# Second and third bf16 parts of the keys and queries computed on VectorE instead of GpSimd, with other program times for some steps

### What is the reference?

```python
x = x + _L0_xattn_ref(_layernorm(x, axis=-1), ctx_1024, ctx_1024, L0_xattn_Wq, ...)
x = x + _L0_ffn_ref(_layernorm(x, axis=-1), L0_ffn_weight)
x = x + _L1_xattn_ref(_layernorm(x, axis=-1), ctx_1024, ctx_1024, L1_xattn_Wq, ...)
x = x + _L1_ffn_ref(_layernorm(x, axis=-1), L1_ffn_gate_w, ...)      # 16 routed experts, top 2, and 2 shared
x = x + _L2_xattn_ref(ctx_1024, _layernorm(x, axis=-1), mask_BxSxS2_ik0, L2_xattn_Wq, ...)
x = x + _L2_ffn_ref(_layernorm(x, axis=-1), L2_ffn_w_gate, ...)      # quantised, inner size 1024
x = x + _L3_xattn_ref(_layernorm(x, axis=-1), ctx_1024, ctx_1024)
x = x + _L3_ffn_ref(_layernorm(x, axis=-1), L3_ffn_qweights, ...)    # 3 quantised blocks with LoRA

# every attention, in its core (q and k projected first in layers 0 to 2):
scores = jnp.einsum('bhsd,bhtd->bhst', qh, kh) * scale
scores = jnp.where(mask, -jnp.inf, scores)
probs = jax.nn.softmax(scores, axis=-1)
out = jnp.einsum('bhst,bhtd->bhsd', probs, vh)
```

### What was edited?

The cast to the middle part and the subtraction that gives the low part move from GpSimd's list to VectorE's, right behind the subtraction that makes the rest. VectorE now waits for its own result before each of the two. Beside that, some program times are other ones, which alters the order in which steps stand in the lists of the engines; the first of each pair of times is that of the kernel before.

```diff
--- before.py
+++ after.py
@@ -140,7 +140,7 @@
     t = START[L, b] + (hg * HPG + HPG - 1 - LEAD[L // 2]) * T / H
     yield t + (3.4 if L < 2 else 5.4)
     part.turn_max(L, b, hg)
-    yield t + (4.0 if L < 2 else 6.6)
+    yield t + (4.2 if L < 2 else 6.4)
     part.rows(L, b, hg)
 
 
@@ -165,7 +165,7 @@
     part.k_out(L, b)
     yield j + 2.8
     part.k_hi(L, b)
-    yield j + 2.0
+    yield j + 3.6
     part.k_rest(L, b)
 
 
@@ -174,11 +174,11 @@
     j = START[L, b] - time_of(L)
     yield j + 5.0
     part.q_out(L, b)
-    yield j + 6.4
+    yield j + 7.2
     part.q_hi(L, b)
     yield j + 8.0
     part.q_rest(L, b)
-    yield j + 8.2
+    yield j + 9.4
     part.v_out(L, b)
     yield j + 11.8
     part.v_take(L, b)
@@ -186,7 +186,7 @@
 
 def norm(part, p, b, t):
 
-    wait = (3.4, 5.8, 6.8) if p[1] in "01" else (5.0, 6.6, 7.6)
+    wait = (3.4, 5.8, 6.8) if p[1] in "01" else (4.0, 6.6, 7.6)
     yield t
     part.ln(p, b)
     yield t + wait[0]
@@ -222,7 +222,7 @@
 
 def project(part, L, b):
     t = START[L, b] + time_of(L) + 6.2
-    wait = (1.0, 6.6, 5.0) if L < 2 else (1.4, 3.2, 2.0)
+    wait = (1.4, 2.6, 5.0) if L < 2 else (1.4, 3.6, 6.0)
     yield t
     part.project_in(L, b)
     yield t + wait[0]
@@ -240,7 +240,7 @@
     yield from norm(part, "l0f", b, t)
     yield t + NORM[0]
     part.ffn0(b)
-    yield t + NORM[0] + 0.8
+    yield t + NORM[0] + 2.4
     part.ffn0_add(b)
     yield from norm(part, "l1a", b, t + NORM[0] + 3.2)
     yield from stacks(part, 1, b)
@@ -289,7 +289,7 @@
     part.shared_mult(E, b)
     yield s + 4.6
     part.shared_tanh(E + 1, b)
-    yield s + 3.8
+    yield s + 5.4
     part.shared_mult(E + 1, b)
     yield s + 7.2
     part.shared_down(b)
@@ -374,20 +374,20 @@
         part.raw_load(c)
         yield 98.0 + 12.0 * c
         part.raw_sum(c)
-    yield 175.2
+    yield 172.0
     part.raw_scale()
     for c in range(6):
         t = ROUND_AT[c // 4] + 9.0 * (c % 4)
-        yield t - 10.8
+        yield t - 6.0
         part.round_load(c)
         yield t
         part.raw_round(c)
     yield LOW_AT
     part.low_load()
     for n in range(2 * NBLK):
-        yield LORA_AT + 13.4 * n
+        yield LORA_AT + 7.0 * n
         part.lora_load(n)
-        yield LORA_AT + 10.8 + 11.8 * n
+        yield LORA_AT + 6.0 + 7.0 * n
         part.lora(n)
 
 
@@ -399,7 +399,7 @@
 def masks_second(part, b):
 
     j, T = START[2, b], TIME[1]
-    t = 50.0 + 20.0 * b if b < 2 else START[2, b - 2] + T + 0.0
+    t = 50.0 + 20.0 * b if b < 2 else START[2, b - 2] + T + 2.0
     if b > 4:
         t = max(j - 1.65 * T, t, LORA_AT + 60.0)
     yield t - 10.0
@@ -439,15 +439,15 @@
     part.token_turn("k", b)
     yield j + 1.8
     part.token_hi("k", b)
-    yield j + 4.6
+    yield j + 4.0
     part.token_rest("k", b)
-    yield j + 6.0
+    yield j + 5.4
     part.token_turn("q", b)
-    yield j + 7.2
+    yield j + 6.6
     part.token_hi("q", b)
-    yield j + 9.4
+    yield j + 8.8
     part.token_rest("q", b)
-    yield j + 12.0
+    yield j + 11.4
     part.value_scale(b)
 
 
@@ -459,7 +459,7 @@
     part.ln("l2f", b)
     yield t + 4.0
     part.apply("l2f", b)
-    yield t + 6.2
+    yield t + 6.4
     part.quantise(b)
     yield t + 11.4
     part.quantised(b)
@@ -497,7 +497,7 @@
     part.k_rest(3, b)
     yield max(k + 4.6, t + 6.6)
     part.turn("l3a", b)
-    yield max(k + 5.8, t + 7.4)
+    yield max(k + 5.8, t + 7.6)
     part.q_hi(3, b)
     yield max(k + 7.2, t + 9.0)
     part.q_rest(3, b)
@@ -510,7 +510,7 @@
     t = START[3, b] + TIME[1] + 7.2
     yield from norm(part, "l3f", b, t)
     for n in range(NBLK):
-        s = t + NORM[1] + 23.8 * n
+        s = t + NORM[1] + 24.0 * n
         yield s
         part.block_in(n, b)
         yield s + 2.4
@@ -1384,6 +1384,7 @@
                 if L == 2 or key is None:
                     V.tensor_tensor(rest, rest if L == 2 else ctx_t[:, b % 4, :, :], hi, ALU.subtract).then_inc(
                         *part_rest.step((what, L, b)))
+                    dve.wait_ge(*part_rest.at((what, L, b)))
                 else:
                     t = tile_of(key).rearrange("p (k t) -> p k t", t=S)
                     if L == 1:
@@ -1392,6 +1393,10 @@
                     else:
                         done = V.tensor_tensor(rest, t, hi, ALU.subtract)
                     done.then_inc(*tile_drained(key))
+                    wait_drained(dve, key)
+                V.tensor_copy(parts[:, 1, n, :, :], rest).then_inc(*part_mid.step((what, L, b)))
+                dve.wait_ge(*part_mid.at((what, L, b)))
+                V.tensor_tensor(parts[:, 2, n, :, :], rest, parts[:, 1, n, :, :], ALU.subtract).then_inc(*part_lo.step((what, L, b)))
 
             def add(key, b, out, base):
                 wait_filled(dve, key)
@@ -1774,27 +1779,6 @@
                     *ln_shift.step((p, b)))
 
             class Part(Idle):
-                def split_low(what, L, b):
-
-                    n = PART[what]
-                    rest = qf[:, n, :, :]
-                    if L == 2 or split_source(what, L, b) is None:
-                        pool.wait_ge(*part_rest.at((what, L, b)))
-                    else:
-                        wait_drained(pool, split_source(what, L, b))
-                    G.tensor_copy(parts[:, 1, n, :, :], rest).then_inc(*part_mid.step((what, L, b)))
-                    pool.wait_ge(*part_mid.at((what, L, b)))
-                    G.tensor_tensor(parts[:, 2, n, :, :], rest, parts[:, 1, n, :, :], ALU.subtract).then_inc(*part_lo.step((what, L, b)))
-
-                def k_rest(L, b):
-                    Part.split_low("k", L, b)
-
-                def q_rest(L, b):
-                    Part.split_low("q", L, b)
-
-                def token_rest(what, b):
-                    Part.split_low(what, 2, b)
-
                 def constants():
                     for name, out, value in (("ident_b", ident_b[:, :], 0.0), ("ds", diag_s[:, :, :, :], 0.0),
                                              ("dt", diag_t[:, :, :, :], 0.0), ("v", v[:, :, :, :, :], 0.0), ("ones", ones[:, :], 1.0), ("wanted", wanted[:, :, :, TOP_K:8], -1.0), ("before", before[:, :], 1.0),
```

### What does the profiler show before the change?

How to read it: one execution, slowest core, us unless ns; L and a number is a source line. 1 busy time by engine, 2 the same in 40 slices (tenths; PEclk the granted TensorE clock), 3 DMA queues, 4 the chain that set the end, 5 groups by cost and what they waited for, 6 DMA issues and landing times.

```text
span 1467.2 us, 25075 instructions
## 1 busy us (share of the span) xinstructions
PE 1202.2 (82%) x8608; PEld 852.6 (58%) x8662; DVE 925.6 (63%) x2497; ACT 829.6 (57%) x1554; POOL 540.5 (37%) x1073
## 2 busy tenths in 40 slices
PE   5988989887898979778898977778888777777765
PEld 3666767665776757556676644455555444454453
DVE  2666655655554558666576778958779585865521
ACT  4665555444555435543565655577676766757651
POOL 4222253555433364655433261232333222213231
PEclk8999999999999989998999988989999898977876
DMA  5654422224665343311766542201212111111000
GB/s 158 196 195 128 145 73 58 58 73 123 181 185 157 106 122 87 101 51 47 203 195 184 151 149 71 81 24 39 62 44 80 44 51 31 57 30 43 8 8 15
DMA packets 98204, 139.96 MB, mean 95 GB/s; under 512 B 12320, under 2 KB 79520, under 8 KB 98080
## 3 DMA queue, kind: packets, MB, share of 16 engines
q1 hardware_dynamic: 90048, 105.58, 24.1%
q0 software_dynamic: 8032, 32.78, 7.7%
HBM read 65.43 MB, written 22.54 MB: 60 GB/s over the span
## 4 chain that ended last, share of the span: by engine, by line
PE 46%; DVE 20%; ACT 14%; POOL 9%; issue 8%; DMA 1%; another core or an unknown queue 1%; SPq 0%; ACTq 0%; DVEq 0%; POOLq 0%
PE ps L881 13%; PE ps L999 4%; PE ps L1089 4%; PE ps L924 3%; DVE neg_max L1484 3%; PE ps L903 3%; PE ps L873 3%; DVE bn L1368 3%; PE ps L889 3%; ACT xn L1221 2%; PE ps L1055 2%; ACT q_st L1276 2%; ACT probs L1264 2%; POOL rstd L1770 2%; PE ps L1009 2%
## 5 line engine op out<-in xcount | busy, mean ns | idle before, releaser
L1264 ACT ACTIVATE probs<-ps 128x384 f32<-128x384 f32 (+1 forms) x512 | 274.4, 542 | 232.6 <-PE ps L927 85.2
L1484 DVE TENSOR_REDUCE neg_max<-ps 128x2 f32<-128x512 f32 x256 | 173.6, 682 | 145.1 <-PE ps L903 83.6
L1767 POOL TENSOR_SCALAR var_eps<-mv 128x2 f32<-128x2 f32 x112 | 26.4, 236 | 530.4 <-DVE mv L1371 528.6
L903 PE MATMUL ps<-k_st,q_st 96*128 96x256 bf16 (+1 forms) x1024 | 192.9, 271 | 29.4 <-DMA q_st<-parts 11.0
L1481 DVE TENSOR_REDUCE tri<-ps 128x3 f32<-128x384 f32 x256 | 139.9, 551 | 121.4 <-PE ps L906 105.8
L924 PE MATMUL ps<-q_st,k_st 104*128 104x256 bf16 (+1 forms) x1024 | 193.6, 272 | 8.3 <-ACT probs L1264 4.3
L999 PE MATMUL ps<-probs,v 128*32 128x256 f32 (+1 forms) x2048 | 137.1, 389 | 31.1 <-ACT probs L1264 30.5
L1276 ACT ACTIVATE q_st<-ps 8x1024 bf16<-8x1024 f32 x128 | 130.1, 1016 | 23.3 <-PE ps L981 16.3
L903 PEld LDWEIGHTS ps<-k_st,q_st 96*128 96x128 bf16 x1024 | 102.0, 103 | 65.3 <-issue 19.4
L924 PEld LDWEIGHTS ps<-q_st,k_st 104*128 104x128 bf16 x1024 | 96.2, 103 | 65.6 <-issue 25.7
L999 PEld LDWEIGHTS ps<-probs,v 128*32 128x32 f32 x2048 | 57.9, 115 | 93.6 <-issue 74.1
(11 more groups left out here) (253 smaller groups left out, 2658.7 us busy)
## 6 DMA issues: line engine op xcount, KB each, us to landing
k_st<-parts SPq DMA_DIRECT2D x192, 128.0 KB
q_st<-parts SPq DMA_DIRECT2D x192, 128.0 KB
x_rows<-wo SPq DMA_DIRECT2D x10, 768.0 KB, 6.2
ctx_t<-in_ctx_t SPq DMA_DIRECT2D x16, 256.0 KB, 3.6
ring<-x_rows SPq DMA_DIRECT2D x31, 128.0 KB
y_rows<-ring SPq DMA_DIRECT2D x31, 128.0 KB
xn_t<-x_rows SPq DMA_DIRECT2D x31, 128.0 KB
y_rows<-vec SPq DMA_DIRECT2D x31, 128.0 KB
```

Of the source, the lines that this page charges most:

```text
L903: last = mm(t[:, c0:c0 + n], head(q_st, r, h, KROWS, j * P, P), head(k_st, r, h, KROWS, 0, n), start=j == 0 or L == 3, stop=L == 3, skip_g ...
L1264: nc.scalar.activation(probs[:, (hg % 2) * HPG + h4, 0:width], tile_of(key)[:, 0:width], ACT.Exp, scale=SCALE).then_inc(*tile_drained(key))
L1484: V.tensor_reduce(neg_max[:, hg, h4, :], tile_of(key).rearrange("p (j t) -> p j t", j=SJ), AX.X, ALU.max, negate=True).then_inc(*tile_drai ...
```

### What were the times without the change?

| | before |
|---|---|
| median of 3 runs | 1468.98 us |
| lowest, highest | 1468.73, 1473.79 us |
| the profiled execution, and its span | 1468.98 us, 1467.2 us |
| TensorE matmul busy | 1202.2 us (82%) |
| VectorE busy | 925.6 us (63%), 2497 instructions |
| ScalarE busy | 829.6 us (57%) |
| GpSimd busy | 540.5 us (37%), 1073 instructions |
| mean granted clock of TensorE | 0.906 of full speed |

### What happened to the run time?

The changed kernel takes 1484.12 us (median of 7 runs, 1474.34 to 1488.35), the kernel before beside it 1472.32 us. The two medians would give 1.0080; the median of all 21 executions of the changed kernel is 1479.69 us. The profiled execution took 1477.11 us with a span of 1475.3 us.

The account below looks back on a forecast made before the run. No single engine was taken to bound the kernel (TensorE 46% of the chain, VectorE 20%, GpSimd 9%). Added work of 24 us less 6 us given back made it 18 us slower, for 1487 us, between 1470 and 1512 us.

Parts of the forecast that it names:

- The size of the new work: On VectorE: 64 x (0.68 + 0.5) = about 75 us of subtractions and casts added to its 926 us.
- The price of the move: Whole kernel: 24 us of added VectorE work on the path, less 6 us given back, net 18 us slower.
- The 24 us: VectorE work on the path: 19 us from the second half, 5 us from the other splits.
- the stacked queries: TensorE's waits for them, 11.0 us in all, were said to leave little more to give back.
- The 6 us given back: ScalarE's 62.6 us wait for the norm's shift: 6 us back if a tenth is due to a split ahead.
- the other program times: Order of steps in the engines' lists: not priced; widen the range to both sides, add nothing to the middle.
- The rival: Work fits VectorE's idle 541 us, norms and stacks come earlier, new order removes TensorE waits: about 1455 us; chance of faster 0.13.

### Why the prediction held in its range, and which of its steps missed

**The main cause.** The kernel became 0.6% to 0.9% slower because moving the cast and the subtraction to VectorE costs 1.3% (with the move alone the kernel took 1487.3 us against 1468.0, ratio 1.0126), and the new program times beside it give back 0.4 to 0.7 points of that as a net of opposite parts. Followed from the move on, adding one group after another: the times of the output projection and the later norm turn 1.0126 into 0.9968; the preparation lane's leave it at 0.9948, within the intervals; six single times bring it to 1.0003; and the places of the splits bring it to 1.0059 in one measurement and 1.0091 in another. The two parts don't add up: followed the other way round, the new times alone, with the steps on GpSimd, already take 1.0050 (1475.7 us), and the move adds only 0.1 to 0.4 points. How much of the loss is the move's depends on the order of steps that it is put into.

**Where the time is on TensorE.** The move lengthens TensorE's idle time. With the move and the splits' new places the span grew by 14.9 us while TensorE was busy for 1202.3 us against 1202.2, with 8608 recorded matmuls in both traces. In the whole change TensorE is idle 9.6 us longer and busy 1.5 us less in the first trace (span 1475.3 us), 14.1 us longer and 5.3 us less in the second (span 1476.0 us). Against that the projection's and the norm's times, without the move, shorten TensorE's busy time, 1191.7 against 1202.2 us, and its idle time by only 2.6 us; the last section tells what the clock has to do with it.

**The size of the new work** was taken as 64 x (0.68 + 0.5) = about 75 us on VectorE. That was right: the trace has 45.4 + 30.8 = 76.2 us.

**The price of the move** was forecast as 24 us less 6 us given back, 18 us. With the move alone it measured 1.26% of 1468 us, 18.5 us. The sum agrees, but its two terms don't, so the agreement is in part luck:

- The 24 us were put at 19 us for the second half and 5 us for the first, because VectorE is busy 77 us in 100 in the second and 52 in the first. In the profiled execution the move had cost 10.3 us when the last item of layers 0 and 1 began and 20.4 us at the last exponential: half in each. Busy share did not tell where added work hurts. Even where VectorE was little more than half busy, TensorE waited for single results of it: over the first 600 us its waits for the normalised outputs of the heads (`o_tok`) rose from 1.0 to 5.8 us and those for the parts of the maxima from 7.1 to 9.4 us. Other waits moved too, that for ScalarE's `o_raw` from 3.5 to 7.0 us and that for the stacked queries from 11.0 to 4.4 us, so these two are not the whole sum; over the whole span the waits for `o_tok` doubled, from 7.6 to 14.8 us, and those for `neg_max`, of layers 2 and 3, rose from 10.7 to 15.8 us. The largest group of waits for `o_tok` is the one that goes with the move: it is 7.4 to 7.6 us in the three traces with the steps on GpSimd and 14.7 to 15.2 us in the eight with the steps on VectorE.

The waits of TensorE over the whole span with the move alone:

```profile
PE ps L903 <- DVE neg_max L1489: 15.8, 15, 3.5
PE ps L889 <- DVE o_tok L1517: 14.8, 14, 4.2
```

- The 6 us given back by a shorter GpSimd list, through the norm's shift, did not appear: ScalarE's wait for it went from 62.6 us to 63.2 us with the move alone. A split was seldom what stood ahead of a norm: in the kernel before, 2 of the 112 norms began on GpSimd right behind one. TensorE's wait for the stacked queries, of which the forecast expected little, fell by 6.6 us, from 11.0 to 4.4 us; but it fell as well with the steps left on GpSimd and only program times changed (4.0 and 3.8 us), so it is not the move's own. What also came back, and was not in the sum, is described in the last section: VectorE operations that GpSimd had held up became shorter by some 27 us.

**That the other program times add nothing to the middle** is the step that failed. They were called unpriced, and only the range was widened. As one bundle, with the steps left on GpSimd, they cost 0.5% (1475.7 us). Inside the bundle are effects of more than a per cent with both signs. The strongest: the output projection's product now stands at 2.6 instead of 6.6 behind its item in layers 0 and 1. That and the later norm's time gain 0.8% without the move (1457.8 us against 1470.2) and 1.6 points with it. The chain from one layer to the next of a sequence runs through the projection, the sum and the norm, and an earlier place in TensorE's in-order list can shorten it; that this is the reason is argued and not shown, as TensorE's wait for normed tiles fell by 8.4 us in the first 600 us (20.9 to 12.5) while its wait for VectorE's reduction `tri` of the scores rose by 11.9 us (1.4 to 13.3). Which of the two, projection or norm, carries the gain was not tried by itself; since most of it is there by item 10, in layers 0 and 1, where only the projection's own times are others, it is read from the trace as the projection's for the most part.

**The forecast of 1487 us against 1484 us** is therefore closer than its argument, which is luck: it left out a give-back of 0.4 to 0.7 points, and its start was the 1468.98 us of three runs, while in the comparison the kernel before took 1472.3 us.

**The rival,** that the added work fits into VectorE's idle time and the new order removes waits, for about 1455 us, is half true. The added work did not fit in, but an order with the projection earlier did gain, and the fastest kernel with it, 1457.8 us, left the two steps on GpSimd. With the move added to those times the ratio rises from 0.9919 to 0.9968, about 0.5 points, and added to all the new times 0.1 to 0.4 points, less than the 1.3% that the move costs in the old order. What an added 1.2 us block costs depends on the order that it is put in.

**What stays open:** why the new places of the splits (later in layers 0 and 1, earlier in layer 2) cost 0.6 to 0.9 points in the whole change, while with the move alone, without the projection's times, they moved the ratio from 1.0126 only to 1.0109, inside the intervals. TensorE's wait for the parts of the maxima moves with them in two pairs (9.9 us to 18.7 us with the move alone, 15.6 us in the changed kernel, 11.1 us with them put back), but it is also 11.3 us with the new places kept and the LoRA spacing put back, and the 4.5 us of difference in the last pair are less than the 8 to 13 us of time at stake. The six single times, about half a point together, were not taken apart.

### What carries over to other kernels?

When a change bundles a move of work with many small changes of order, price the order as well: here a few program times, chiefly one that sets a step of the chain between layers 4 us earlier, gained 0.8% alone and 1.6 points beside the move, while 76 us of moved work cost 1.3%. Run the move alone and the order alone before any story is told, and expect that the two don't add up; a trace's most visible stall (12 us at one place) may cost little, as a lead over the kernel before can be lost elsewhere if something else limits the rest. Compare the starts of the same items in two traces, and TensorE's busy and idle time apart, rather than shares of the chain by engine.

### What did the runs show of the hardware?

GpSimd delayed some VectorE operations that worked in SBUF at the same time. In the kernel before, the same VectorE operation on a 128x1024 tile took 0.75 us alone and 1.68 us when it started just behind a GpSimd subtraction of 1.16 us (timeline of the kernel before, start and duration in us):

```profile
1031.47 1.16 POOL L1787 TENSOR_TENSOR parts<-qf,parts 128x512 bf16<-128x512 f32 x1
1031.49 1.68 DVE L1713 TENSOR_SCALAR ring<-ring,before 128x1024 f32<-128x1024 f32 x1
```

Over all 16 of that operation, minimum, median and maximum in ns, first before, then after the change:

```profile
L1713 DVE TENSOR_SCALAR ring<-ring,before x16: 752/753/1692, 762.1 to 1288.3; 128x1024 f32<-128x1024 f32 x16
```
```profile
L1718 DVE TENSOR_SCALAR ring<-ring,before x16: 752/753/753, 750.7 to 1294.4; 128x1024 f32<-128x1024 f32 x16
```

Such delays are why VectorE's busy time grew by 48 us and not by 76: in the kernel before, the VectorE operations that overlap one of the 128 moved steps took some 26 us more in all than the shortest of their kind, and with the move alone the operations that VectorE had before are some 25 us shorter in sum. The Trainium skill, page "SBUF — State Buffer", section "SBUF: two separate sides", says of the port pair that the two engines share, for a VectorE operation in a 2-port mode or with two inputs in SBUF, that the one that "starts first gets the pair for the whole instruction; the other fully blocks". The trace agrees nearly: 0.93 us were added, where GpSimd's operation ended 1.14 us after VectorE's had started. On the same data VectorE is also the faster engine: the subtraction took 0.71 us there against 1.17 us on GpSimd, the cast 0.48 us against 0.62 us.

The granted clock of TensorE rose in a stretch where waits were removed. Between 150 and 300 us (PE, PEld, DVE, ACT and POOL busy, then the clock), first before, then after the change:

```profile
150.00:300.00 150.00, 136.44 (x1083) 103.43 (x1083) 93.67 (x302) 76.94 (x155) 62.84 (x159) 0.93 0.28 81
```
```profile
150.00:300.00 150.00, 135.18 (x1119) 100.30 (x1118) 102.95 (x325) 77.37 (x156) 52.73 (x145) 0.99 0.31 93
```

TensorE ran 36 more recorded matmuls in 1.3 us less of busy time. The clock has two levels, 2.4 and 1.2 GHz; a mean of 0.93 is some 21 of 150 us at the lower one, a mean of 0.99 some 3 us. In the kernel before TensorE had been busy for 8.1 of the 10 us between 230 and 240 us, in which and behind which one of those falls lies (0.85, then 0.75 up to 247.7 us), and for 8.7 us in the changed kernel, which kept the full clock there. As an estimate from these rows the clock gives at most (0.99 - 0.93) x 150 = 9 us of the lead in layers 0 and 1. Over the whole span it is nearly the same in both profiled executions, 0.906 and 0.908, and it is not lower in the slower kernel, so it does not explain the loss.

It does bear on the gain of the projection's and the norm's times. The traces' clock records, laid over TensorE's busy time, give 230 us of busy time at the lower clock in the kernel before and 212 us with these times alone. At half the speed 18 us less of that are 9 us of time, as an estimate from these numbers, which is most of the 10.5 us by which TensorE was busy less. It bears on the spread too: beside this run, executions of the kernel before went from 1462.95 us at a mean clock of 0.911 to 1477.62 us at 0.897. Whether the clock is the cause or follows from fewer gaps, no run here separates.
